# Expert biases on VectorE in the first batch; pair scores and masks with PSUM operands, short additions on x

### What does this kernel compute?

```python
# graph 0 (graph 1: exp(-leaky_relu), masked to 0, over its row sum)
h = x @ W; s1 = h @ a1; s2 = h @ a2
e = leaky_relu(s1[:, :, None] + s2[:, None, :], negative_slope=0.2)
att = softmax(where(adj > 0, e, -9e15), axis=1)
x = x + elu(att @ h)

# experts
gate_scores = x @ Wg + bg                    # top 2 of 8 give the mask mf
h = gelu(einsum('td,edh->teh', x, W1) + b1)
y = einsum('teh,ehd->ted', h, W2) + b2
x = x + einsum('ted,te->td', y, mf)

# product keys: 16 rows of keys_table and values_table for each token and head,
# added up with softmax weights, then causal attention in each head
```

### What was edited?

For the first batch the bias of each expert is no longer a product of a row of ones and the bias, added on TensorE; the biases lie on all partitions, and VectorE adds bias times gate to x. In later batches the experts are as before. The gate's bias is added by VectorE in all batches. In all batches but the first, ScalarE writes the pair scores times the slope, VectorE takes the larger of that and the scores from PSUM, the mask is made tile by tile in PSUM, and the two additions on x around the exponential of the elu run in pieces of 64 columns. TensorE waits for the masked scores, not the unmasked ones, before it goes on to the attention.

```diff
-        b2_sb = sb("b2_sb", [1, E * D])
-        gb_sb = sb("gb_sb", [1, E])
+        b2_sb = sb("b2_sb", [P, E * D])
+        gb_sb = sb("gb_sb", [P, E])
+        neg_ps = bank[5]
...
# TensorE, gates
-                    mm(o, xT[:, t * P:(t + 1) * P], gw_sb[:, :], start=True, stop=False)
-                    last = mm(o, ones[:, :], gb_sb[:, :], start=False, stop=True)
+                    last = mm(o, xT[:, t * P:(t + 1) * P], gw_sb[:, :], start=True, stop=True)
# TensorE, down
-                    last = mm(o, ones[:, :], b2_sb[:, e * D:(e + 1) * D], start=False, stop=True)
+                    if not first:
+                        last = mm(o, ones[:, :], b2_sb[0:1, e * D:(e + 1) * D], start=False, stop=True)
# TensorE, late
-                    pe.wait_ge(z_ready, NT * (2 * f + int(step == GRAPH1) + 1))
+                    pe.wait_ge(masked, NT * (2 * f + int(step == GRAPH1) + 1))
# ScalarE, pair_scores
+                    if first:
...
+                    else:
+                        A(att[:, t, :], src_ps[:, :], ACT.Identity, bias=hx[:, t, D:D + 1], scale=SLOPE)\
+                            .then_inc(z_ready, 1)
# VectorE, graph_scores
-                    V.tensor_copy(wx[:, g, D:D + 2], bank[7][:, 2 * g:2 * g + 2])
+                    V.tensor_scalar(wx[:, g, D:D + 1], bank[7][:, 2 * g + 1:2 * g + 2], SLOPE, None, ALU.mult)
+                    V.tensor_copy(wx[:, g, D + 1:D + 2], bank[7][:, 2 * g + 1:2 * g + 2])
# VectorE, mask_pairs (first: as before)
+            def pieces(first, width):
+                if first:
+                    return [(slice(0, NT), slice(0, D))]
+                return [(t, slice(w, w + width)) for t in range(NT) for w in range(0, D, width)]
...
+                    dve.wait_ge(z_ready, NT * (2 * f + g + 1))
+                    for t in range(NT):
+                        cs.append(mark(V.scalar_tensor_tensor(att[:, t, :], src_ps[:, :], hx[:, t, D + 1:D + 2],
+                                                              att[:, t, :], ALU.add, ALU.max)))
+                for t in range(NT):
+                    mask = neg[:, t, :]
+                    if first:
                         after(max(c, cs[t]))
+                    else:
+                        mask = neg_ps[:, :]
+                        after(cs[-1])
+                        c = mark(V.tensor_scalar(mask, adj_sb[:, t, :], 0.0, -NEG_BIG if g else NEG_BIG,
+                                                 ALU.is_equal if g else ALU.is_le, ALU.mult))
+                        after(c)
+                    if g == 0:
+                        c = mark(V.tensor_tensor_reduce(
+                            out=att[:, t, :], in0=att[:, t, :], in1=mask, scale=1.0, scalar=LOWEST,
                             op0=ALU.add, op1=ALU.max, accum_out=colmax[:, t:t + 1]))
...
+                    else:
+                        c = mark(V.tensor_tensor(att[:, t, :], att[:, t, :], mask, ALU.add))
+                        after(c)
+                        dve.sem_inc(masked, 1)
+                    cs.append(c)
# VectorE, received and elu
-                after(mark(V.scalar_tensor_tensor(xn[:, :, :], xn[:, :, :], 0.0, xb[:, :, :], ALU.max, ALU.add)))
+                if not first:
+                    dve.wait_ge(elu_in, 2 * f + g + 1)
+                for t, w in pieces(first, 64):
+                    c = mark(V.scalar_tensor_tensor(xn[:, t, w], xn[:, t, w], 0.0, xb[:, t, w], ALU.max, ALU.add))
+                after(c)
...
-                after(mark(V.scalar_tensor_tensor(xb[:, :, :], ex[:, :, :], -1.0, xn[:, :, :], ALU.add, ALU.add)))
+                for t, w in pieces(first, 64):
+                    c = mark(V.scalar_tensor_tensor(xb[:, t, w], ex[:, t, w], -1.0, xn[:, t, w], ALU.add, ALU.add))
+                after(c)
# VectorE, add_expert
+                if first:
+                    for t in range(NT):
+                        c = mark(V.scalar_tensor_tensor(
+                            xb[:, t, :], b2_sb[:, e * D:(e + 1) * D], gate[:, t, e:e + 1],
+                            xb[:, t, :], ALU.mult, ALU.add))
+                    after(c)
```

More of the change, by code:

```diff
@@ L209, in program @@
         weight_loads = [
-            (wpkT_sb, wpkT), (keysT_sb, keysT), (gw_sb[:, :], gate_w), (gb_sb[:, :], gate_b),
-            (b1_sb[:, :, :], b1), (b2_sb[:, :], b2), (w1_sb[:, :, :], w1), (w2_sb[:, :, :, :], w2),
+            (wpkT_sb, wpkT), (keysT_sb, keysT), (gw_sb[:, :], gate_w), (gb_sb[:, :], gate_b.broadcast_to([P, E])),
+            (b1_sb[:, :, :], b1), (b2_sb[:, :], b2.broadcast_to([P, E * D])), (w1_sb[:, :, :], w1), (w2_sb[:, :, :, :], w2),
             (wq_sb[:, :], wq), (wo_sb[:, :], wo),
@@ L398, in up, with down @@
                        start=True, stop=True).then_inc(up_ready, 1)
-            def down(f, e):
+            def down(f, e, first):
                 pe.wait_ge(gelu_done, HC * (E * f + e + 1))
@@ L406, in down, with early @@
                     for c in range(HC):
-                        mm(o, hid[:, (HC * e + c) % 4, t * P:(t + 1) * P], w2_sb[:, e, c, :],
-                           start=(c == 0), stop=False)
-                    last = mm(o, ones[:, :], b2_sb[:, e * D:(e + 1) * D], start=False, stop=True)
+                        last = mm(o, hid[:, (HC * e + c) % 4, t * P:(t + 1) * P], w2_sb[:, e, c, :],
+                                  start=(c == 0), stop=first and c == HC - 1)
+                    if not first:
+                        last = mm(o, ones[:, :], b2_sb[0:1, e * D:(e + 1) * D], start=False, stop=True)
                 last.then_inc(down_ready, 1)
-            def early(f, step):
+            def early(f, step, first=False):
                 if step in (GRAPH0, GRAPH1):
@@ L419, in early @@
                 if UP + 1 <= step <= UP + E:
-                    down(f, step - UP - 1)
+                    down(f, step - UP - 1, first)
             def late(f, step, attention_next):
@@ L542, in _ @@
             for step in range(STEPS):
-                early(0, step)
+                early(0, step, True)
                 if step == GATE:
@@ L592, in copy_xT, with pair_scores @@
                 A(xT[:, :], tr_ps[:, :], ACT.Copy).then_inc(xT_ready, 1)
-            def pair_scores(f, g):
+            def pair_scores(f, g, first):
                 act.wait_ge(hx_ready, 2 * f + g + 1)
@@ L602, in pair_scores @@
                 for t in range(NT):
-                    A(att[:, t, :], src_ps[:, :], ACT.Identity, bias=hx[:, t, D + 1:D + 2])\
-                        .then_inc(z_ready, 1)
+                    if first:
+                        A(att[:, t, :], src_ps[:, :], ACT.Identity, bias=hx[:, t, D + 1:D + 2]).then_inc(z_ready, 1)
+                    else:
+                        A(att[:, t, :], src_ps[:, :], ACT.Identity, bias=hx[:, t, D:D + 1], scale=SLOPE)\
+                            .then_inc(z_ready, 1)
             def pair_weights(f, g):
@@ L631, in early @@
                 if step in (GRAPH0, GRAPH1):
-                    pair_scores(f, int(step == GRAPH1))
+                    pair_scores(f, int(step == GRAPH1), first)
                 if UP <= step < UP + E:
@@ L816, in normalise, with mask_pairs @@
                 last.then_inc(xn_ready, 1)
-            def mask_pairs(f, g):
+            def pieces(first, width):
+                if first:
+                    return [(slice(0, NT), slice(0, D))]
+                return [(t, slice(w, w + width)) for t in range(NT) for w in range(0, D, width)]
+            def mask_pairs(f, g, first):
                 if g == 0:
                     dve.wait_ge(adj_in, 16 * (f + 1))
-                c = mark(V.tensor_scalar(neg[:, :, :], adj_sb[:, :, :], 0.0, -NEG_BIG if g else NEG_BIG,
-                                         ALU.is_equal if g else ALU.is_le, ALU.mult))
@@ L825, in mask_pairs @@
                 cs = []
-                for t in range(NT):
[L827 to L831, removed]
-                        after(max(c, cs[t]))
-                        cs[t] = mark(V.tensor_tensor_reduce(
-                            out=att[:, t, :], in0=att[:, t, :], in1=neg[:, t, :], scale=1.0, scalar=LOWEST,
+                if first:
+                    c = mark(V.tensor_scalar(neg[:, :, :], adj_sb[:, :, :], 0.0, -NEG_BIG if g else NEG_BIG,
+                                             ALU.is_equal if g else ALU.is_le, ALU.mult))
+                    for t in range(NT):
+                        dve.wait_ge(z_ready, NT * (2 * f + g) + t + 1)
+                        cs.append(mark(V.scalar_tensor_tensor(att[:, t, :], att[:, t, :], SLOPE, att[:, t, :],
+                                                              ALU.mult, ALU.max)))
+                else:
[3 more added lines that the diff above has]
+                                                              att[:, t, :], ALU.add, ALU.max)))
@@ new lines, in mask_pairs @@
+                for t in range(NT):
+                    mask = neg[:, t, :]
+                    if first:
```

(56 more changed lines are left out.)

### What did one profiled run look like?

How to read it: one execution, slowest core, us unless ns; L and a number is a source line. 1 busy time by engine, 2 the same in 40 slices (tenths; PEclk the granted TensorE clock), 3 DMA queues, 4 the chain that set the end, 5 groups by cost and what they waited for, 6 DMA issues and landing times.

```text
span 10108.8 us, 180401 instructions
## 1 busy us (share of the span) xinstructions
PE 7179.5 (71%) x29040; PEld 5547.4 (55%) x29040; DVE 5560.3 (55%) x23956; ACT 4096.8 (41%) x12195; POOL 7536.1 (75%) x7948
## 2 busy tenths in 40 slices
PE   6776767667676776767767677676776767767766
PEld 4555555556555555555556555555555555555545
DVE  5555555555555555555555555555555555555553
ACT  3443444344344443434434344443443434434333
POOL 3777777777777777777777777777777777777777
PEclk8888888888888887888888888888888888888888
DMA  2334343343433434343343433434334343343333
GB/s 77 109 109 116 109 115 109 109 115 109 115 109 110 114 109 115 109 115 109 109 115 109 115 109 109 115 110 116 109 109 115 110 115 109 109 115 109 110 109 103
DMA packets 474515, 1115.91 MB, mean 110 GB/s; under 512 B 161075, under 2 KB 210483, under 8 KB 472948
## 3 DMA queue, kind: packets, MB, share of 16 engines
q0 software_dynamic: 381024, 1040.96, 36.2%
q1 hardware_dynamic: 67924, 50.53, 1.9%
q10 hardware_dynamic: 24384, 12.53, 0.6%
HBM read 1099.19 MB, written 4.19 MB: 109 GB/s over the span
## 4 chain that ended last, share of the span: by engine, by line
ACTq 26%; PE 20%; issue 18%; ACT 17%; DVE 12%; POOL 5%; SPq 2%; DMA 1%; DVEq 0%; POOLq 0%
ACTq L673 24%; ACT diag L682 9%; PE bank L467 7%; POOL rows L321 5%; PE bank L480 4%; ACT L655 2%; PE bank L439 2%; PE bank L483 2%; SPq L278 2%; ACTq L666 1%; ACT hid L625 1%; DVE yb L1038 1%; ACT wexp L655 1%; PE bank L449 1%; ACT prob L695 1%
## 5 line engine op out<-in xcount | busy, mean ns | idle before, releaser
L321 POOL DMA_INDIRECT rows<-table,row_i x7938 | 7534.8, 949 | 2554.9 <-issue 2403.2
L467 PE MATMUL bank<-rows,diag 128*128 128x256 f32 x16384 | 4087.9, 412 | 906.5 <-ACT kv L688 718.4
L467 PEld LDWEIGHTS bank<-rows,diag 128*128 128x128 f32 x16384 | 3419.2, 210 | 1557.0 <-issue 887.1
L682 ACT ACTIVATE diag<-ident,wgt 128x128 f32<-128x128 f32 x8192 | 2441.6, 389 | 3.6 <-DVE wgt L1016 3.6
L688 ACT ACTIVATE kv<-bank 128x256 f32<-128x256 f32 x512 | 196.3, 383 | 4247.5 <-issue 3369.2
L951 DVE MAX8 half<-bank 128x8 f32<-128x128 f32 x1024 | 254.5, 290 | 1851.7 <-PE bank L449 1824.1
L480 PE MATMUL bank<-kT,qT 128*128 128x128 f32 (+3 forms) x1024 | 545.9, 630 | 174.8 <-DVE kT L1034 174.8
L695 ACT ACTIVATE prob<-bank,nrow 128x128 f32<-128x128 f32 (+3 forms) x512 | 270.1, 528 | 822.6 <-DVE nrow L1022 822.6
L993 DVE TENSOR_TENSOR pick<-bank,pos 128x864 f32<-128x864 f32 x512 | 541.4, 1057 | 17.6
L996 DVE TENSOR_TENSOR pick<-pick,bank 128x864 f32<-128x864 f32 x512 | 539.4, 1054 | 17.8
L999 DVE TENSOR_REDUCE row_f<-pick 128x16 f32<-128x864 f32 x512 | 539.1, 1053 | 17.7
(11 more groups left out here) (134 smaller groups left out, 8656.2 us busy)
## 6 DMA issues: line engine op xcount, KB each, us to landing
rows<-table SPq DMA_DIRECT2D x20320, 1.0 KB
rows<-table ACTq DMA_DIRECT2D x12192, 1.0 KB
rows<-table,row_i POOLq DMA_INDIRECT x7938
adj_sb<-adjT SPq DMA_DIRECT2D x16, 1024.0 KB
xb<-x_in SPq DMA_DIRECT2D x16, 256.0 KB
out<-yb SPq DMA_DIRECT2D x15, 256.0 KB, 3.1
w_sb<-w SPq DMA_DIRECT2D x2, 1024.0 KB
rows<-wpkT SPq DMA_DIRECT2D x1, 512.0 KB
```

The source lines that it names most:

```text
L321: pool.indirect_dma_start(rows[:, GROUP * ring + k, :], None, table, bass.IndirectOffsetOnAxis(ap=row_i[:, par, t, GROUP * g + k:GROUP * g ...
L467: last = mm(kv_ps[:, 0:2 * D], diag[:, t % 2, k, :], rows[:, slot, :], start=(k == 0), stop=(k == TOPK - 1))
L682: last = A(diag[:, t % 2, k, :], ident[:, :], ACT.Copy, scale=wgt[:, par, t, k:k + 1])
```

### What were the times without the change?

| | |
|---|---|
| time, median of 3 runs | 10125.37 us |
| the profiled execution | 10110.56 us, span 10108.8 us |
| busy | GpSimd 7536.1, TensorE 7179.5, VectorE 5560.3, ScalarE 4096.8 us |
| granted clock of TensorE, mean | 0.844 |
| first gather starts | 136.13 us |
| GpSimd idle before that gather | 134.04 us, until VectorE's row numbers |
| last gather starts | 10090.89 us |

### What did the forecast say?

GpSimd's row gathers were taken to bound the kernel; 10125 us minus 20 before the first gather and minus 19 from gathers no longer stretched gave 10086 us, range 10070 to 10106.

### What happened to the run time?

The kernel needs nearly the same time, 0.19% more.

| | before | after |
|---|---|---|
| time, median | 10130.44 us (20 runs) | 10149.67 us (20 runs, 10141.28 to 10158.45) |
| ratio | | 1.0019, 95% interval 1.0013 to 1.0025 |
| the profiled execution | 10110.56 us | 10149.33 us, span 10147.5 us |
| first gather starts | 136.13 us | 114.80 us |
| GpSimd busy, all gathers | 7534.8 us | 7507.6 us |

The kernel became slower by 19 us in the medians. The sum over these two: the first gather starts 21.3 us earlier, the gathers are 27.2 us shorter, GpSimd idles 88.6 us longer between them, and the end behind the last gather is 1.3 us shorter; together 38.8 us more, and the spans differ by 38.7 us.

What follows compares the result with a forecast made beforehand.

Steps and rivals of the forecast that it cites:

- GpSimd issues gathers without a pause: Whole kernel: GpSimd bounds it with 7938 gathers, one every 1.25 us, its only real wait before the first.
- 19 to 20 us before the first gather: Before the first gather: experts 18 us shorter, gate about 2 us, setup copies 0.3 us longer; 19 to 20 us earlier.
- gathers that stretch beside mask and additions: Loop: gathers take 1.60 us beside the mask, 1.36 beside additions, against 0.95; limit about 25 us, 19 us taken as won.
- the mask block grows by 2.2 us: VectorE's mask block, twice a batch: about 2.2 us longer, eight products of 512 columns replacing one of 2048 and waiting for each other.
- VectorE idles long enough for it, in most heads: Loop: VectorE's idle time takes in the mask block's 2.2 us growth in most heads.
- The way to the other side: Loop: longer mask blocks delay GpSimd's row numbers, 66 us minus 39 won, about 10152 us; chance 0.04 slower, 0.08 within 0.2%.
- The pieces of 64 columns: Loop additions on x: with masks in PSUM, pieces remove most of the gathers' stretching; 19 us together.

Runs made afterwards that it cites:

- the first-batch part alone: The kernel before with only the biases moved to VectorE, experts in the first batch and the gate in all: 10111.58 us, ratio 0.998.
- the longer block: The kernel before with four more VectorE operations of 512 columns in each mask block of the loop, to an unread tile: 10174.71 us, ratio 1.0042.

### Why was the prediction wrong?

The main cause of the outcome: in the loop, VectorE's mask block, in which it takes the pair scores of one graph from the leaky ReLU to the masked scores, grew from 6.3 to 9.0 us, twice a batch. That made the loop of TensorE, ScalarE and VectorE take 628.4 us a batch, where GpSimd, with its shorter gathers, needs about 620. The row numbers' lead over GpSimd, 25 us at first, lasted four batches; after that GpSimd waited, 79 us for row numbers and 10 us for buffers. Three runs show it. With the former scores and masks put back into the changed kernel it took 10106.6 us instead of 10149.7 us. With nothing but four more VectorE operations in the mask blocks of the kernel before, the batch took 628.6 us instead of 622.7 us, and the kernel 10174.7 instead of 10131.5 us. With TensorE waiting for the masked scores but the masks as before, the ratio to the kernel before was 0.9975, the same as without that wait, so the later release of TensorE costs nothing that can be seen. The longer block was not alone: of the 43 us between the first of these runs and the changed kernel, about 19 need the additions in 64-column pieces beside it.

Point by point:

- Forecast: GpSimd issues gathers without a pause, one every 1.25 us, and is the bound. True of the kernel before. What was not looked at is by how much. A batch of GpSimd takes some 622 us there; 6.0 us more of VectorE's time, in the run with the four added operations, gave the other loop 628.6 us, so it had next to nothing to spare.
- Forecast: 19 to 20 us before the first gather. Right, with the terms a little low: that gather starts 21.3 us earlier, an expert takes 3.50 us instead of 5.93 us, which is 19.4 us for eight where 18 were forecast, and the first-batch part alone makes the kernel 20 us faster.
- Forecast: gathers that stretch beside mask and additions are worth at most 25 us, of which 19 us go. As busy time this was low: the gathers' sum fell by 27.2 us. As time it was wrong. With the pieces alone on top of the first batch, 5 us came (10111.6 to 10106.6 us); of the masks' part nothing arrived, as GpSimd spent it waiting.
- Forecast: the mask block grows by 2.2 us and "VectorE idles long enough for it, in most heads". The idle time is the step that failed. VectorE's idle time, 1851.7 us ahead of its first operation on the key scores, did not absorb the growth: 1824.1 us of it are spent waiting for TensorE, and TensorE in turn waits for VectorE behind each mask block, behind the second 3.2 us longer than before. The two blocks grew by 5.4 us a batch in place of the 4.4 forecast, and a batch became 5.7 us longer, with the pieces; with the additions whole it became 3.6 us longer. The growth had been put down to eight products of 512 columns in place of one of 2048; in a block four masks of 691 ns replace one of 1252 ns, which is 1.5 us, and most of the rest is the time that masks and maskings wait for each other.
- The way to the other side, a delay of the row numbers of 30 times 2.2 us, 66 us, minus the 39 won, about 10152 us, names the mechanism that came about, and its chance had been put low (0.04 for slower, 0.08 for within 0.2%, where the measured ratio of 1.0019 just falls). That its number lies 2 us from the measured 10149.7 us is luck: it lets every block's growth count from the first batch on, where the lead covered four batches; it counts the growth too small, and the pieces not at all; and it starts from 10125 us, where the kernel before has its median at 10130.4 us.
- The pieces of 64 columns were forecast only as a gain. They make VectorE's work 1.1 us longer twice a batch. While GpSimd is the bound they win 5 us; with the new masks the loop is the bound, and with the additions whole the changed kernel takes 10130.4 instead of 10149.7 us.

That gathers stretch agrees with the Trainium skill, page "SBUF — State Buffer", section "Who interferes with whom": a VectorE instruction in a 2-port mode, or with two inputs in SBUF against a GpSimd instruction that reads SBUF, holds a port pair that GpSimd needs, while one with a single SBUF input outside those modes does not. Here gathers over 1.0 us held 28.5 us too much in the kernel before, 18.7 us of it beside the mask into SBUF and 9.2 us beside the additions on x, and 2.3 us after the change.

The price of the cure agrees with the Trainium skill, page "VectorE: DVE Perf Modes", section "Why PSUM operands drop a tier", by which fp32 work with a PSUM operand runs at the plain rate: 512 columns of the mask took 691 ns into PSUM, and 2048 columns took 1252 ns into SBUF, that is 313 ns for 512.

Left open: how long the other loop would take in the kernel before if GpSimd never held it up. The runs bound it from above only, by the 622 to 623 us of a batch. An estimate: if each microsecond of VectorE's counts, the changed kernel's 628.4 us less 5.4 for the blocks and 2.1 for the pieces give 621 us, and the 628.6 us with the four added operations less 6.0 give 623 us. GpSimd's gathers and plain spacing in the kernel before add up to 622.1 us, so the two loops were all but level.

### What carries over to other kernels?

Before work is moved off the engine that is the bound, ask how far behind it the next loop is: time an engine idles while it waits inside that loop is no room. A lead between a producer and the bound engine hides the turn at first, so look at it batch by batch; and make each relief of the bound engine pay for what it adds elsewhere, one part at a time, since here the first-batch part and the pieces were worth 25 us by themselves, the new masks cost 19 us beside the first-batch part, and with them in place the pieces turned from a gain of 5 us into a loss of 19.

### What did the runs show of the hardware?

- The duration of a plain gather is not the same in every execution. In the profiled executions of the kernel before, of the changed one and of the one with the first batch alone, the median gather took 946 ns; in those with the masks put back, with whole additions and with the longer block it took 949 ns, and 947 ns in the one with TensorE's wait alone. Over 7938 gathers 3 ns are 24 us. Such an offset would explain why the profiled execution of the kernel before took 10110.6 us where its other runs took 10124 to 10135 us, but for three of 10111 to 10114 us, and why the profiled execution of the first batch alone took 10089.2 us beside 10108 to 10114 us; the other runs have no trace, so this is argued and not shown. The changed kernel, whose loop is the bound, has no such outlier: 10149.3 us profiled, 10149.7 us median.

```profile
L322 POOL DMA_INDIRECT rows<-table,row_i x7938: 940/946/1169, 114.8 to 10130.9; - x199
```

```profile
L322 POOL DMA_INDIRECT rows<-table,row_i x7938: 942/949/1910, 115.1 to 10085.9; - x199
```

These are the gathers' durations, least, median and most, in ns, of the changed kernel and of the one with the masks put back.

- Operations of VectorE with two inputs in SBUF also lengthen gathers, not only the mask: the four extra ones in each block raised the sum of the gathers over 1.0 us from 28.5 to 47.2 us too much. How much depends on when the gather starts. In the kernel before, a gather that started 0.1 to 0.2 us into an addition over 512 columns took 1.36 us, as the one below does; at 0.2 to 0.3 us it took 1.26 to 1.31 us, at 0.3 to 0.4 us 1.17 to 1.21 us, and at 0.5 to 0.6 us 0.97 to 0.99 us, so that each ended some 1.5 us after the addition had started, as if held until the addition ends. A piece of 64 columns lasts 0.22 us, and in the changed kernel all gathers over 1.0 us together held 2.3 us too much. The maskings behind the mask in SBUF, with two inputs there too, lengthened none of the gathers beside them (0.95 us each), but those started at other moments of the operation, so this is no test of the kind of operation.

```profile
5248.83 0.67 DVE L883 SCALAR_TENSOR_TENSOR xn<-xn,xb 128x512 f32<-128x512 f32 x1
5248.96 1.36 POOL L321 DMA_INDIRECT rows<-table,row_i  x1 [0.30 <-issue]
```

- Without the bias products behind them, the products of an expert ran through: 16 of them took 1.78 us, where four took 0.45 to 0.64 us and each pair of bias products 0.41 us.
